# Two layers with expert mixtures on one core: tables and one-hot columns of 128 rows, a rounded bias product, and a second PSUM bank for the last block's outputs

### What does this kernel compute?

```python
h = x_normed * pw_g[pathway] + pw_b[pathway]; h = _ln(h, cp_g[compartment], cp_b[compartment])
t = _ln(x, tm_g[time_steps], tm_b[time_steps])          # tables of 5 rows
m, n, r = (x + _mlp_ln(state, ...)[:, None, :] for state in (memory, noise, resource))
s = _ln(x, ms_g[scale_type], ms_b[scale_type])          # a table of 3 rows
cat = jnp.concatenate([w[0]*h, w[1]*t, w[2]*m, w[3]*n, w[4]*r, w[5]*s], axis=-1)
c = _ln(silu(cat @ int_W1 + int_b1) @ int_W2 + int_b2, int_g, int_be)
x = x + moe(c)                                          # 8 experts, top 2 of each token
```

### What does the change do?

It does four things. (1) Tables, ids, one-hot columns and `idval` get 128 rows instead of 40; the added rows are zero, and `idval` is -1 there, so that the added one-hot rows are zero too. The DMAs of the tables and ids grow from 40 to 128 rows, DVE's casts and comparison run over 128 partitions, and POOL clears the bias table once. (2) The bias of the second product becomes one fp32r product of 128 rows: `bias2` holds the rounded bias in row 0 and its remainder in row 32, other rows are zero, and the stationary operand is all ones. DVE makes `bias2` once with four instructions in `cond_tables`. (3) For block 7 the output products k = 0 to 14 alternate between banks 4 (even) and 2 (odd); k = 15 goes to bank 4. So the products k = 2 to 14 wait for the one two places back; k = 0 and k = 15 wait for the one directly before, as all did. (4) Two waits guard bank 2: k = 1 waits for ACT's copy of block 7's values out of it (`q2`), and layer 1's tile 1 waits for ACT's last reading of it (`e55`).

```diff
-    tabs_raw = whole("tabs_raw", [LO + 8, 3, P])
-    idval = whole("idval", [LO + 8, 1])
+    tabs_raw = whole("tabs_raw", [P, 3, P])
+    idval = whole("idval", [P, 1])
...
-    tabs = [at(H, 1, "tabs_hl", [LO + 8, 4, P], F32R),
+    tabs = [at(H, 1, "tabs_hl", [P, 4, P], F32R),
...
-    onehot = [nc.alloc_sbuf_tensor_at(f"onehot{k}", [LO + 8, BLK], F32R, offset=ids_byte[k])[:] for k in range(2)]
+    onehot = [nc.alloc_sbuf_tensor_at(f"onehot{k}", [P, BLK], F32R, offset=ids_byte[k])[:] for k in range(2)]
...
     def out_bank(b, k):
+        if b == NBLK - 1:
+            return bank[2 if last_pairs(k) and k % 2 else 4]
         return bank[4] if b >= SECOND_BANK else bank[4 + k % 2]
+
+    def last_pairs(k):
+
+        return k < TILES * 4 - 1
...
-            n = 16 * b + k - (1 if b > SECOND_BANK or b == SECOND_BANK and k > 0 else 2)
-            if n >= 0:
-                w.wait_ge(*out_act.at(n // 16, f"e{4 * (n % 16) + 3}"))
+            if b == NBLK - 1 and k == 1:
+                w.wait_ge(*attn_act.at(b, "q2"))
+            else:
+                one = b == SECOND_BANK and k > 0 or b == SECOND_BANK + 1 or b == NBLK - 1 and (k == 0 or not last_pairs(k))
+                n = 16 * b + k - (1 if one else 2)
+                if n >= 0:
+                    w.wait_ge(*out_act.at(n // 16, f"e{4 * (n % 16) + 3}"))
...
-            e.matmul(tiles_of(y_bank(b)), ones[0:1, :], b2_rows[0:1, :].unsqueeze(1).broadcast_to([1, TILES, P]), start=True,
-                     stop=False)
+            w.wait_ge(*cond_dve.at(0, "marks"))
+            e.matmul(tiles_of(y_bank(b)), ones_r, bias2.unsqueeze(1).broadcast_to([P, TILES, P]), start=True, stop=False)
...
+            elif t == 1:
+                w.wait_ge(*out_act.at(NBLK - 1, "e55"))
...
+            e.memset(bias2.bitcast(F32), 0.0).then_inc(*s.up(0, "b2zero"))
+            w.wait_ge(*s.at(0, "b2zero"))
+            w.wait_ge(*s.at(0, "lo3"))
+            rounded = tabs[1][LO:LO + 1, 0, :]
+            e.tensor_copy(bias2[0:1, :], b2_rows[0:1, :]).then_inc(*s.up(0, "b2hi"))
+            e.tensor_copy(rounded, b2_rows[LO:LO + 1, :]).then_inc(*s.up(0, "b2tmp"))
+            w.wait_ge(*s.at(0, "b2tmp"))
+            e.tensor_tensor(bias2[LO:LO + 1, :], b2_rows[LO:LO + 1, :], rounded.bitcast(F32), ALU.subtract).then_inc(
+                *s.up(0, "b2lo"))
...
+            e.memset(bias_raw, 0.0).then_inc(*tab_zeroed.up(0, "bias"))
```

More of the change, by code:

```diff
@@ L283, in build @@
     mlp_h = at(H, 1, "mlp_h", [P, 3, NBATCH])
-    mlp_o = at(H, 1, "mlp_o", [NBATCH, 3, P])
+    mlp_o, mlp_o_byte = placed(H, 1, "mlp_o", [NBATCH, 3, P])
+    bias2 = nc.alloc_sbuf_tensor_at("bias2", [P, P], F32R, offset=mlp_o_byte)[:]
     mlp_st = at(H, 1, "mlp_st", [NBATCH, 3, 6])
@@ L291, in build @@
     tabT = at(H, 1, "tabT", [P, 3, LO + 8])
-    bias_raw = at(H, 1, "bias_raw", [LO + 8, P])
+    bias_raw = at(H, 1, "bias_raw", [P, P])
     assert at_word[H, 1] <= 3 * BLK
@@ L298, in build @@
     s1T, s1T_byte = placed(H, 1, "s1T", [P, BLK])
-    tabs = [at(H, 1, "tabs_hl", [LO + 8, 4, P], F32R),
-            nc.alloc_sbuf_tensor_at("tabs_tmp", [LO + 8, 4, P], F32R, offset=s1T_byte)[:]]
-    ids, ids_byte = zip(*(placed(H, 1, f"ids{k}", [LO + 8, BLK], I32) for k in range(2)))
-    onehot = [nc.alloc_sbuf_tensor_at(f"onehot{k}", [LO + 8, BLK], F32R, offset=ids_byte[k])[:] for k in range(2)]
+    tabs = [at(H, 1, "tabs_hl", [P, 4, P], F32R),
+            nc.alloc_sbuf_tensor_at("tabs_tmp", [P, 4, P], F32R, offset=s1T_byte)[:]]
+    ids, ids_byte = zip(*(placed(H, 1, f"ids{k}", [P, BLK], I32) for k in range(2)))
+    onehot = [nc.alloc_sbuf_tensor_at(f"onehot{k}", [P, BLK], F32R, offset=ids_byte[k])[:] for k in range(2)]
     pw = at(H, 1, "pw", [P, TILES, 2 * P])
@@ L403, in build @@
                                             ("n", 9), ("z", 3), "wx0", "wx", "base", ("t", 6), "bias", ("hi", 4),
-                                            ("tmp", 4), ("lo", 4), "marks", "filled"))
+                                            ("tmp", 4), ("lo", 4), "b2zero", "b2hi", "b2tmp", "b2lo", "marks", "filled"))
     cond_act = signal("cond_act", *numbered(("h", 3), ("T", 3)))
-    tab_zeroed = signal("tab_zeroed", "tabT")
+    tab_zeroed = signal("tab_zeroed", "tabT", "bias")
     norm_dve = signal("norm_dve", *["n1" + n for n in NORM], *["n2" + n for n in NORM])
@@ L1242, in cond_bias @@
             w.wait_ge(*cond_pe.at(0, "bias"))
-            e.tensor_copy(bias_raw, bank[6][0:LO + 8, 128:256]).then_inc(*cond_dve.up(0, "bias"))
+            w.wait_ge(*tab_zeroed.at(0, "bias"))
+            e.tensor_copy(bias_raw[0:LO + 8, :], bank[6][0:LO + 8, 128:256]).then_inc(*cond_dve.up(0, "bias"))
         def cond_tables():
@@ L2132, in layout @@
         + [f[pre + "cp_b"].T, f[pre + "tm_b"].T, f[pre + "ms_b"].T, np.zeros((P, 8), np.float32)], 1)
-    tabs = np.zeros((LO + 8, 3, P), np.float32)
-    ids = np.zeros((LO + 8, NTOK), f["itok_BxS_0_4"].dtype)
+    tabs = np.zeros((P, 3, P), np.float32)
+    ids = np.zeros((P, NTOK), f["itok_BxS_0_4"].dtype)
     for o in (0, LO):
@@ L2156, in layout @@
     sel[np.arange(E0), np.arange(E0)] = sel[LO + np.arange(E0), np.arange(E0)] = 1
-    val = np.full((LO + 8, 1), -1, np.float32)
+    val = np.full((P, 1), -1, np.float32)
     for o in (0, LO):
```

### Where does the old version spend its time?

The page is one execution under the profiler, slowest core; times in us unless marked ns, Lnnn a source line. Parts: engine busy times, 40 slices in busy tenths (PEclk is TensorE's granted clock), DMA queues, the critical chain, the costliest instruction groups (busy, mean ns, idle before and its releaser), DMA issues.

```text
span 873.0 us, 12682 instructions
## 1 busy us (share of the span) xinstructions
PE 721.3 (83%) x3291; PEld 523.5 (60%) x3291; DVE 650.5 (75%) x1810; ACT 541.3 (62%) x1549; POOL 525.0 (60%) x480
## 2 busy tenths in 40 slices
PE   2122797999999999999889899998798898889991
PEld 1011574787777778777668667765454565566660
DVE  3797988889998898998897858877677765532432
ACT  5413344566766777686657668666767766657671
POOL 4836678395584693874845525474346377767552
PEclk9999999999999999999999999999968999999996
DMA  7799949990000000000001000015112122226425
GB/s 223 211 121 123 121 73 125 129 123 15 2 13 1 0 1 2 1 5 2 1 1 43 26 5 24 11 44 176 38 37 65 45 82 69 71 68 187 126 79 159
DMA packets 71546, 57.77 MB, mean 66 GB/s; under 512 B 5580, under 2 KB 65044, under 8 KB 71348
## 3 DMA queue, kind: packets, MB, share of 16 engines
q1 hardware_dynamic: 65396, 43.39, 30.7%
q0 software_dynamic: 6080, 13.58, 4.7%
HBM read 27.50 MB, written 29.44 MB: 65 GB/s over the span
## 4 chain that ended last, share of the span: by engine, by line
PE 41%; DVE 26%; issue 11%; POOL 11%; ACT 8%; DMA 2%; SPq 1%; POOLq 0%; DVEq 0%; ACTq 0%
POOL av_l L1900 6%; PE bank L615 5%; PE bank L616 5%; PE bank L622 4%; PE bank L849 3%; PE bank L533 3%; DVE z_l L1156 3%; POOL planes L1955 3%; DVE osum_l L1030 3%; ACT terms L1718 2%; PE bank L604 2%; PE bank L670 2%; POOL zl_l L1906 2%; DVE sc_l L996 2%; PE bank L671 2%
## 5 line engine op out<-in xcount | busy, mean ns | idle before, releaser
L1906 POOL TENSOR_TENSOR zl_l<-z_l,zh_l 128x512 fp32r<-128x512 f32 x128 | 166.2, 1305 | 148.4 <-ACT zh_l L1668 148.3
L1718 ACT ACTIVATE terms<-bank,w_out_l 128x128 f32<-128x128 f32 x512 | 163.7, 498 | 91.2 <-PE bank L672 86.6
L1900 POOL TENSOR_TENSOR av_l<-sc_l,kd_l 128x512 f32<-128x512 f32 x124 | 150.9, 1252 | 47.1 <-ACT sc_l L1611 38.4
L615 PE MATMUL bank<-zh_l,wqkvhi_l 128*128 128x512 f32 x384 | 157.8, 411 | 1.7 <-ACT qT_l L1677 1.7
L616 PE MATMUL bank<-zh_l,wqkvlo_l 128*128 128x512 f32 x384 | 154.4, 402 | 0.0
L622 PE MATMUL bank<-zl_l,wqkvhi_l 128*128 128x512 f32 x384 | 112.4, 401 | 1.4 <-POOL zl_l L1906 1.4
L1156 DVE TENSOR_TENSOR z_l<-x0T_l,bank 128x512 f32<-128x512 f32 x128 | 86.9, 679 | 28.1 <-PE bank L604 24.8
L1668 ACT ACTIVATE zh_l<-z_l 128x512 fp32r<-128x512 f32 x128 | 85.1, 665 | 26.7 <-PE bank L622 20.2
L1955 POOL DMA_INDIRECT planes<-res_l,dest_l x78 | 76.0, 975 | 35.0 <-issue 28.0
L1030 DVE TENSOR_REDUCE osum_l<-av_l 128x32 f32<-128x512 f32 x128 | 82.7, 677 | 11.8 <-POOL av_l L1900 11.6
L615 PEld LDWEIGHTS bank<-zh_l,wqkvhi_l 128*128 128x128 f32 x384 | 73.9, 193 | 22.6 <-issue 6.9
(11 more groups left out here) (282 smaller groups left out, 1574.3 us busy)
## 6 DMA issues: line engine op xcount, KB each, us to landing
sorted<-zero_row SPq DMA_DIRECT2D x2, 8775.0 KB, 75.9
xs_l<-sorted SPq DMA_DIRECT2D x78, 65.0 KB
parts_l<-planes SPq DMA_DIRECT2D x16, 256.0 KB, 5.2
w_ff_l<-in_w_ff SPq DMA_DIRECT2D x8, 384.0 KB, 6.3
xT_l<-in_xT SPq DMA_DIRECT2D x8, 256.0 KB, 4.1
x<-in_x_tok SPq DMA_DIRECT2D x1, 2048.0 KB, 9.3
out<-x SPq DMA_DIRECT2D x8, 256.0 KB
planes<-res_l,dest_l POOLq DMA_INDIRECT x78, 2.2
```

Of the source, the lines that this page charges most:

```text
L615: e.matmul(bank[i], wqkv[0][:, k, i, :], zh[n % RING], start=k == 0, stop=False)
L1718: e.activation(terms[four // 2][:, :, n % 8], ob[:, col(i)], ACT.Copy, bias=0.0, scale=w_out[b % 2][:, j, n:n + 1]).then_inc(*out_act.up(b ...
L1900: e.tensor_tensor(dst, p, v, ALU.mult).then_inc(*av_made.up(av_count(b, n)[0], "av"))
L1906: e.tensor_tensor(zl[n % RING], z[n % 3], zh[n % RING].bitcast(F32), ALU.subtract).then_inc(*z_split.up(n, "z"))
```

### What were the times without the change?

| | |
|---|---|
| median of 3 runs | 874.56 us (871.04 to 876.95) |
| the profiled execution, its own time | 874.79 us |
| its span, first to last instruction | 873.0 us |
| PE busy | 721.3 us (83%), 3,291 products |
| DVE, ACT, POOL busy | 650.5, 541.3, 525.0 us |
| mean granted clock of TensorE | 0.966 |
| the chain that ended last, by engine | PE 41%, DVE 26%, issue 11%, POOL 11%, ACT 8%, DMA 2%, SP's queue 1% |

### What was expected?

PE was taken to bound the kernel from 480 to 765 us. The terms, 4.9 + 6.1 + 6.0 + 2.0 - 0.9 = 18.1 us, two thirds passed on (12.1), gave 874.8 - 12.1 = 862.7 us, range 855 to 870.

### Did it help?

New time over old: 0.9898, so faster.

The changed kernel takes 868.58 us (median of 6 runs, 862.89 to 871.53), the kernel before, run between them on the same chip, 875.98 us (6 runs, 871.04 to 879.97). The ratio is 0.9898 with a 95% interval of 0.9866 to 0.9929: 1.0% faster, between 6 and 12 us. The forecast was 862.7 us in a range of 855 to 870. The time lies in the range, but outside the likeliest case's own 858.5 to 866.5, and next to rival B's 868.8.

A forecast was written before the change was run, and what follows sets the result against it.

The forecast's parts named there:

- likeliest case: Whole kernel: the forecast itself, 862.7 us, within 858.5 to 866.5, chance 0.52.
- rival B: Whole kernel: DVE takes over at once, only a third of the gain comes through, 6.0 us: 868.8 us; chance 0.17.
- What bounds the kernel: 480 to 765 us: PE is what most work waits for, busy 90%, with DVE not far behind at 71%.
- Bias product: Six of eight blocks' bias products on the chain: 0.24 us instead of 1.05, 4.9 us off.
- Tables of 128 rows: 21 table products on the chain: 0.29 us less each, 6.1 us off (4.0 to 8.2).
- Clock: Block 7's outputs, 630 to 682 us: half of 12 us from falls of the clock saved, 6 us.
- Second bank: Block 7's outputs: of PE's 3.4 us of waits for ACT's reading of the bank, 2.0 us goes.
- What is added: Four small DVE instructions at step 98 cost 0.9 us; larger ids loads stay hidden.
- The share: All terms together: two thirds of the 18.1 us comes through, 12.1 us.
- A: Table products: 40 rows are not the cause, so neither tables nor clock gain; 870.8 us, chance 0.12.
- C: The clock stays up: 26.2 us off, three quarters through, 19.7 us: 855.1 us; chance 0.14.
- D: 682 to 765 us: the clock falls where it now stands, up to 19 us lost, 881.7 us; chance 0.05.

The follow-up runs named there:

- 64-row run: Changed kernel with its 32 table products taken over rows 0 to 63 of the padded 128, against the kernel before: 878.34 us, ratio 1.0038.
- filler: Changed kernel plus eight extra products ahead of PE's one-hot wait in blocks 4 to 7, against the kernel before: 867.44 us, ratio 0.991.

### Why was the prediction right, and where it was not?

The direction and the range held; the split did not. By its own steps:

- **What bounds the kernel.** PE, from 480 to 765 us: wrong as one statement, already ahead of block 2's bias product, where PE is busy 95% and still waits for layer 0's z. From the keys to that product the gain is 4.0 us (596.61 - 371.58 against 589.88 - 368.87), as forecast ("shorter by about 4"), but with luck: some 1.6 of it is the fall of the clock in before alone. The edits there are worth 12 x 0.29 + 2 x 0.81 = 5.1 us by the prediction's prices, so a little under half came through. In the rest 11.8 us of PE's busy time went and in this pair 3.0 us of time.
- **Bias product.** Its price was right (0.24 us for 1.05), its gain was not: nothing alone (1.0004), nothing that can be told in company. The step that failed is the share of two thirds for this term. The traces show why in three blocks: behind the products of blocks 3 and 4 PE waits for silu instead, and between block 1's and block 2's the wait for layer 0's z grew by what the product lost, from 1.8 us in before to 2.3 with the bias alone. For the others the cause is not separated.
- **Tables of 128 rows.** The inference that the row count is the cause held, and the 64-row run confirms it. But the term was undersized. The price of 0.29 us is the lower end of what the starts give, 0.28 to 0.40: the third start (0.34 against 0.23) belongs to it. And it counted the 21 products on the chain, 6.1 us, of which 4.1 were to come through; the part alone measured 7.0 (5 to 9). Over all 32 products 9 to 13 us went, and a half to three quarters came through. That a product off the recorded chain can stand on it once its neighbours move is my reading and was not tried.
- **Clock.** Block 7's outputs went from 0.77 to 0.90, above the 0.85 that was named, and the step still failed, since other falls took their place: the 83 us behind them went from 1.00 to 0.96. From block 2's bias product on, the half-clock time is 2 x 0.08 x 169 = 27 us before and 2 x 0.07 x 166 = 23 us after. Of the 6 us forecast some 2 were there to be had; and with filler, which holds the clock up at the longest new fall, no time was seen to come back.
- **Second bank.** PE's waits for ACT's reading of the bank in the stretch of block 7's outputs (623 to 675 us) are 1.4 us, one wait, against 3.4 before, the "under 1.6" forecast:

```profile
PE bank L681 <- ACT terms L1741: 1.4, 1, 1.4
```

  The gain in time, 1.3 us by the forecast, is too small for these runs: 2.3 us alone and 2.5 in company, each with nothing in its interval.
- **What is added.** The 0.9 us of DVE left out the held cast, some 2.7 us, for which the earlier trace rows gave no sign. It was covered: three products in a row of the line that waits for the z's queued behind it (L604 before, L611 after) start 5.69 and 3.00 us apart in both traces, from 462.01 us in before and 459.55 in after. The larger ids loads land in 2.8 us (4.1 was assumed from another load) and nothing waits for them.

```profile
ids_l<-in_ids SPq DMA_DIRECT2D x8, 256.0 KB, 2.8
```

- **The share.** One share of two thirds for all terms was the weakest step. For the bias it was nothing. For the rows it was 0.6 of 1.3 us in block 2's stretch, where PE was busy 95%, and 3.9 of 5.3 us from there on, at the same clock. That the time fell in the range is in part luck: the rows gave 7.0 us where 4.1 were forecast, and so made up for much of what the bias and the clock did not give. "What is late next is DVE" was right as far as it went; the waits for ACT grew nearly as much.
- **The rivals.** A (rows cost nothing) falls by the spacing and by the rows alone. B (DVE takes over, 868.8 us) names the time and half of the mechanism: PE waits 5.4 us more for DVE, not the 8 that were to decide it, and 4.7 more for ACT. C falls. D came in part: 2 x 0.04 x 83 = 6.6 us at half clock in the place that it named, short of the 24 from which it would have decided.

What stays open is why bias and bank without the rows make the kernel slower (1.0035, and 1.0038 with 64 rows). The rows are worth 7.0 us alone and 0.0137 x 876 = 12.0 us on top of the other two, 5 us apart with an uncertainty of 4. The clock is lower in these two kernels, 0.956 and 0.958 in the mean of their runs; whether it is the cause was not tried. Their two profiled executions bear on it: from block 2's bias product to block 7's they take 151.84 us at a clock of 0.85 and 145.61 at 0.92, so 22 us more at half clock go with 6.2 us more time, 0.28 for each.

### What carries over to other kernels?

Where short products stand between full ones, look at the starts of the neighbours too: a product with another row count cost 0.28 to 0.40 us on top of its own 0.23 here, and padding it with zeros was worth more than making a rarer product four times as fast. Take a share of the gain for each term and stretch, not one for all, and take it from the waits and not from the busy share: where PE was busy 95%, the bias gave nothing and the rows half, since PE already waited for another engine's result. Before two traces are subtracted, see how far the same stretch differs between kernels that are alike there. Before a clock term is counted, ask whether PE is what the stretch waits for; filler that held the clock up in a stretch that waits for DVE and ACT gave nothing that could be told from its own cost.

### What did the runs show of the hardware?

A 64-row product between 128-row products costs as much as a 40-row one, 0.43 us to the next start and 0.1 us more at each neighbour, where one of 128 rows costs 0.23. The Trainium skill says (TensorEngine Tiling (Array Packing), "Key Properties") that a change of the tiling mode drains the engine. No row here shows a drain or the mode itself; if a product of fewer rows is such a change, the starts agree, and the two changes around one product cost 0.28 to 0.40 us.

A cast on DVE that takes 0.24 us takes 2.96 or 3.11 us beside two subtractions on POOL, and ends when they end, whether it has 128 rows or one. The Trainium skill says (SBUF — State Buffer, "Who interferes with whom") that DVE and GpSimd share one pair of ports, that a cast can claim it, and that the loser is blocked for the other's whole instruction; the two runs agree that the cast waits, here through two instructions. By the same section of the Trainium skill the one that issues first has the pair, and here the casts' records start 0.4 and 0.5 us ahead of POOL's: either a record's start does not tell who issued first, or the order was another here, and no run decides it.

The clock fell at places in the changed kernel where it had not fallen before, the longest of them behind a pause of PE of 3.5 us (2.6 in before for the same wait in the same block, without a fall), and it stayed up there when the pause was filled with products.
